# Four vectors of a tridiagonal step move to PSUM, two row broadcasts become transposes, one ScalarE product moves ahead of a root

**Profile.** One profiled execution on the slowest core, in us unless ns is written; L12 is line 12 of the kernel. 1 busy time (PEld: TensorE's weight loads), 2 busy tenths in 40 slices (PEclk: granted clock), 3 DMA queues, 4 the chain that ended last, 5 costly groups with the idle time before them and its releaser, 6 DMA issues.

```text
span 764.3 us, 14224 instructions; the slowest of 8 cores (761.7 to 764.3 us)
## 1 busy us (share of the span) xinstructions
PE 393.8 (52%) x2444; PEld 314.7 (41%) x2444; DVE 693.3 (91%) x4984; ACT 246.2 (32%) x965; POOL 280.2 (37%) x1166
## 2 busy tenths in 40 slices
PE   4882047776655544333225316620000179999996
PEld 3772046665544433222113215410000058877873
DVE  6788999999999999999998999999999848888883
ACT  1220023333333343334332219920000034454552
POOL 2551035655555555555552003320000014434432
PEclk9999999999999999999999999975555569999999
DMA  4000000000000000000000003300000001122111
GB/s 87 1 2 0 0 2 1 2 2 1 3 2 0 3 1 3 2 1 3 2 1 2 13 0 91 105 1 0 0 0 0 0 1 52 53 56 75 52 53 52
DMA packets 9406, 13.88 MB, mean 18 GB/s; under 512 B 2666, under 2 KB 3298, under 8 KB 9315
## 3 DMA queue, kind: packets, MB, share of 16 engines
q1 hardware_dynamic: 9315, 12.97, 6.3%
HBM read 9.03 MB, written 3.93 MB: 17 GB/s over the span
## 4 chain that ended last, share of the span: by engine, by line
DVE 51%; issue 22%; PE 20%; ACT 3%; DMA 2%; POOL 1%; DVEq 0%; POOLq 0%; ACTq 0%; SPq 0%
PE bank L1913 9%; DVE yv L873 3%; DVE F L906 2%; DVE dm L894 2%; DMA xin<-in_x_dram 2%; DVE av L864 2%; DVE F L901 2%; DVE sgh L857 2%; PE bank L1978 2%; DVE q L911 2%; DVE nw L898 2%; DVE lf L695 2%; DVE k L920 1%; DVE rv L882 1%; DVE qg L925 1%
## 5 line engine op out<-in xcount | busy, mean ns | idle before, releaser
L1405 ACT ACTIVATE sq<-bank 119x1 f32<-119x1 f32 (+58 forms) x118 | 19.5, 166 | 269.2 <-PE bank L1780 269.2
L1788 PE MATMUL bank<-F,yv 119*119 119x2 f32 (+58 forms) x236 | 42.8, 250 | 107.0 <-DVE yv L873 106.9
L1788 PEld LDWEIGHTS bank<-F,yv 119*119 119x119 f32 (+58 forms) x236 | 32.5, 192 | 128.2 <-DVE yv L873 128.1
L1760 PE MATMUL bank<-C,F 118*118 118x118 f32 (+58 forms) x236 | 53.5, 322 | 44.7 <-DVE F L901 44.5
L1699 POOL TENSOR_TENSOR outL<-outA,outH 121x512 fp32r<-121x512 f32 x16 | 20.7, 1291 | 135.4 <-DVE outH L424 135.4
L1599 POOL TENSOR_TENSOR colp<-LQ,RPS 118x1 f32<-118x1 f32 (+58 forms) x117 | 21.8, 187 | 110.5 <-ACT RPS L1367 110.5
L1760 PEld LDWEIGHTS bank<-C,F 118*118 118x118 f32 (+58 forms) x236 | 32.2, 191 | 54.8 <-DVE F L901 54.7
L1685 POOL TENSOR_TENSOR prn<-pr,rsum 128x512 f32<-128x512 f32 x32 | 33.2, 1057 | 55.9 <-DVE rsum L1315 55.9
L1768 PE MATMUL bank<-C,F 118*118 118x118 f32 (+58 forms) x236 | 51.4, 313 | 0.0
L1878 PE MATMUL bank<-C,ev 120*120 120x120 f32 x1 | 0.5, 456 | 86.2 <-DVE bi L971 86.2
L1784 PE MATMUL bank<-F,LQ 119*119 119x1 f32 (+58 forms) x236 | 40.5, 240 | 0.0
(11 more groups left out here) (552 smaller groups left out, 1824.2 us busy)
## 6 DMA issues: line engine op xcount, KB each, us to landing
xin<-in_x_dram SPq DMA_DIRECT2D x16, 240.0 KB, 2.9
xres<-in_x_dram SPq DMA_DIRECT2D x16, 240.0 KB, 3.0
out_dram<-res SPq DMA_DIRECT2D x16, 240.0 KB, 2.7
w_sb<-in_L_gnn_W_dram SPq DMA_DIRECT2D x2, 256.0 KB
C<-consts_dram SPq DMA_DIRECT2D x1, 326.0 KB, 4.3
gwb<-in_L_gnn_g_w_dram SPq DMA_DIRECT2D x1, 60.0 KB
thb<-in_L_gnn_th_w_dram SPq DMA_DIRECT2D x1, 60.0 KB
phb<-in_L_gnn_ph_w_dram SPq DMA_DIRECT2D x1, 60.0 KB
```

The lines of the kernel that those rows point to most:

```text
L1760: mm(bank[0][0:n, 0:n], spread(F[0:n, 3 * k + 4:3 * k + 5], n), ident[0:n, 0:n], start=True, stop=True).then_inc(s_row, 1)
L1788: mm(bank[4][0:m, k:k + 129:128], spread(yv[0:m, k:k + 1], m), F[0:m, 3 * k + 2:3 * k + 4], start=True, stop=True).then_inc(s_dy, 1)
```

**Old kernel.**

| what | us |
|---|---|
| median of 3 executions | 766.16 |
| lowest, highest | 765.86, 766.37 |
| span of the profiled execution, slowest core (no other time of it is recorded) | 764.3 |
| spans of the 8 cores in that execution | 761.7 to 764.3 |
| VectorE busy in that span | 693.3 |
| TensorE matmul busy | 393.8 |
| GpSimd busy | 280.2 |
| ScalarE busy | 246.2 |

**Task.**

```python
Lap = jnp.diag(degv) - A
Ln = dinv[:, None] * Lap * dinv[None, :]
_, U = jnp.linalg.eigh(Ln)
agg = jnp.einsum('vn,bvd->bnd', U, features)
h = jax.nn.relu(agg @ W1 + b1)
out = h @ W2 + b2
...                                   # non-local attention and batch norm give z
return jnp.einsum('nv,bvd->bnd', U, z) + z
```

**Modification.** The vectors `av`, `um` and `dm` become columns 1 to 3 of PSUM bank 7 (whose column 0 holds the product with `LQ`), and `sgh` becomes column 500 of bank 2; each is one column, used again in every step, where it was one SBUF column per step. The two broadcasts of a row, `rows` and `x_rows`, were matmuls with the identity and become transposes. On ScalarE, the product with the rows of p (`p_term`) comes before the root `sq` in each step instead of after it.

```diff
-        av = sb("av", P, STEPS)
-        sgh = sb("sgh", P, STEPS)
-        um = sb("um", P, STEPS)
-        dm = sb("dm", P, STEPS)
...
+            av, um, dm, sgh = bank[7][:, 1:2], bank[7][:, 2:3], bank[7][:, 3:4], bank[2][:, 500:501]
...
-                ch.mark(TS(sgh[0:m, c], DX[0:m, 2:3], 0.0, 0.5, ALU.is_lt, ALU.subtract))
+                ch.mark(TS(sgh[0:m], DX[0:m, 2:3], 0.0, 0.5, ALU.is_lt, ALU.subtract))
...
-                    ch.mark(STT(out=av[0:m, c], in0=x_(k - 1, m), scalar=DX[0:m, 1:2], in1=AX_[0:m, 0:1],
+                    ch.mark(STT(out=av[0:m], in0=x_(k - 1, m), scalar=DX[0:m, 1:2], in1=AX_[0:m, 0:1],
...
-                ch.mark(STT(out=SG[0:m, c], in0=sq[0:m, c], scalar=1e-9, in1=sgh[0:m, c], op0=ALU.max, op1=ALU.mult))
+                ch.mark(STT(out=SG[0:m, c], in0=sq[0:m, c], scalar=1e-9, in1=sgh[0:m], op0=ALU.max, op1=ALU.mult))
...
-                    STT(out=yv[0:m, c], in0=qg[0:m, k - 1:k], scalar=DX[0:m, 0:1], in1=av[0:m, c],
+                    STT(out=yv[0:m, c], in0=qg[0:m, k - 1:k], scalar=DX[0:m, 0:1], in1=av[0:m],
...
-                ch.mark(TT(um[0:m, c], yv[0:m, c], SB[0:m, c], ALU.mult))
+                ch.mark(TT(um[0:m], yv[0:m, c], SB[0:m, c], ALU.mult))
...
-                ch.mark(TT(dm[0:n, c], cols[0:n, c] if k > 0 else A1[0:n, n:n + 1], um[0:n, c], ALU.subtract))
+                ch.mark(TT(dm[0:n], cols[0:n, c] if k > 0 else A1[0:n, n:n + 1], um[0:n], ALU.subtract))
...
-                TT(F[0:n, 3 * k + 4:3 * k + 5], dm[0:n, c], rv[0:n, c], ALU.mult).then_inc(s_pg, 1)
+                TT(F[0:n, 3 * k + 4:3 * k + 5], dm[0:n], rv[0:n, c], ALU.mult).then_inc(s_pg, 1)
...
-                STT(out=x_(k + 1, n), in0=xms[0:n, c], scalar=nw[0:n, c], in1=um[0:n, c],
+                STT(out=x_(k + 1, n), in0=xms[0:n, c], scalar=nw[0:n, c], in1=um[0:n],
...
             for k in range(STEPS):
+                if k >= 1:
+                    p_term(k - 1)
                 act.wait_ge(s_dx, k + 1)
                 act.activation(sq[0:N - 1 - k, k:k + 1], bank[3][0:N - 1 - k, 3:4], ACT.Sqrt,
                                scale=4.0).then_inc(s_sq, 1)
...
-                if k >= 1:
-                    p_term(k - 1)
...
-                mm(bank[0][0:n, 0:n], spread(F[0:n, 3 * k + 4:3 * k + 5], n), ident[0:n, 0:n], start=True,
-                   stop=True).then_inc(s_row, 1)
+                pe.transpose(bank[0][0:n, 0:n], spread(F[0:n, 3 * k + 4:3 * k + 5], n), ident[0:n, 0:n]).then_inc(s_row, 1)
...
-                mm(RX[k % 2][0:n, 0:n], spread(F[0:n, 3 * k + 3:3 * k + 4], n), ident[0:n, 0:n], start=True,
-                   stop=True).then_inc(s_xrow, 1)
+                pe.transpose(RX[k % 2][0:n, 0:n], spread(F[0:n, 3 * k + 3:3 * k + 4], n), ident[0:n, 0:n]).then_inc(s_xrow, 1)
```

**Forecast.** The prediction took VectorE to bound the stretch. It credited 10 us from the holds and 2.5 us from the row broadcast, together about 13 us, and forecast 753 us, range 743 to 765.

**Outcome.** The kernel now needs 1.5% less time.

The changed kernel takes 754.69 us (754.50 to 755.78) against 766.19 us before in the same comparison: ratio 0.9854, 95% interval 0.9840 to 0.9868, 11.5 us less. The profiled execution spans 752.7 us on its slowest core (cores 750.3 to 752.7).

What follows compares the result with a forecast made beforehand.

Steps and rivals of the forecast that it cites:

- The main cause: At F and yv on VectorE: GpSimd's subtraction holds them; with dm and av in PSUM the hold vanishes, 10 us credited.
- the prediction's sum: Holds at F and yv: 5 us before the leaf, 6.4 and 2 us from 98 to 300 us, 13 us.
- three quarters: Share of 13 us credited, 10 us, since other two-SBUF-input operations stay and GpSimd's subtractions move earlier into them.
- The transposes: Row broadcast, two passes in 0.73 us: one pass less may give 0.1 us in some 25 steps, 2.5 us.
- no loss there: ScalarE's order: with the rows sooner, the product should be out of the way before the root's input arrives.
- The way to a slower time: VectorE writes to PSUM complete later: three pairs per step, 118 steps, 0.06 us each, 21 us, near 774 us; slower 0.14.

**Why the prediction was right.**

753 us was predicted, with a range of 743 to 765, and 754.69 us was measured.

**The main cause is the one named: VectorE is no longer held while GpSimd subtracts.** The prediction read the hold from F = dm * rv and from yv, which each ended within 0.02 us of GpSimd's matrix subtraction in a step of n = 114. With the four vectors in PSUM and nothing else changed the kernel took 754.36 us, 12.4 us less than before, and in the steps down to about n = 105 F fell from 310 to 151 ns and yv from 373 to 219 (medians). With only av and dm in PSUM, the vectors that these two read, it took 755.82 us, 10.6 us less; with only um and sgh 764.51 us, 1.9 us less, F and yv held as before. It is the number of tensors that an operation reads from SBUF that counts, not PSUM as such. With the transposes and the earlier product but no vector in PSUM (763.29 us) the first subtraction came earlier, and the hold left yv (0.22 us) and went to SG = sq * sgh (0.28 us); with um and sgh put into PSUM beside that (759.35 us) SG took 0.15 us under the same subtraction. The Trainium skill says the same ("SBUF — State Buffer", "Who interferes with whom"): a VectorE instruction with two SBUF inputs contends with a GpSimd instruction that reads SBUF; one with at most one SBUF input, outside VectorE's two-port modes, does not. The traces agree, F at 0.15 us under a subtraction of 0.42 us that before kept it for 0.31.

**The holds were larger than the prediction's sum.** It added up 13 us of holds at F and yv and credited three quarters, 10 us, for fear that operations which still read two SBUF tensors would be held instead. With only the four vectors moved, F, yv and SG became shorter by 10.5, 4.1 and 1.6 us over all the steps, 16.2 us, and the kernel by 12.4 us. The sum had left out SG and put F about 1.6 us too low (half of the 5 us of the first 17 steps and the 6.4 us from 98 to 300 us make 8.9). The share that came back was three quarters, but not for the reason given. qg, which reads two SBUF tensors, took 204 ns against 201 before. Part of the rest went into the writes to PSUM, 2.9 us; where the remainder went stays open.

**The transposes were sized about right:** 2.5 us forecast, 1.9 us measured, from 754.36 us with the vectors alone to 752.47 us with vectors and transposes. At n = 114 the broadcast takes one pass and 0.44 us instead of two and 0.73 (medians from n = 117 to 105: 0.51 and 0.71), and the weight load for the next product starts 0.13 us after the new x is written instead of 0.24 us. The gain is at the largest sizes: 0.12 us of a step from n = 118 to 105, 0.03 from 103 to 75, none below. This fits the room that VectorE leaves: before the change it was busy for 35.0 of the 44 us from 14 to 58 us, but for 100.0 of the 102 us from 98 to 200 us.

**The step that failed is "no loss there" for ScalarE's order.** The prediction asked only whether the earlier product would delay the root. It hardly does: the root started a median of 0.04 us after its input's product had ended, with either order, and 0.29 us at most with the product early. But the product also releases GpSimd's first subtraction, and at middle sizes that then lies over qg, which reads two SBUF tensors, instead of coming after it, where it meets yv, which now reads one. Between 190 and 282 us qg has a mean of 256 ns, against 201 with the root first, while VectorE sat idle for 0.0 us, with either order, before sgh, the operation that waits for the root. With the root put first again the changed kernel took 752.47 us, so this part of the change costs 2.2 us, or 2.8 us if each time is set against the kernel before of its own comparison (14.3 us less against 11.5). Over all the steps qg accounts for 1.6 us of it (25.6 against 24.0 us); where the rest lies stays open. The order is also why the stage from n = 75 to 45 gained next to nothing: 2.995 us a step against 3.005 before, but 2.928 with the root first.

The prediction had seen that the subtractions would move earlier into such operations, but took that off the vectors' credit instead of pricing it as a loss of the order. The 3 us that it held back are about what the order cost. No working stood behind the three quarters, so that this fits so well is luck; net of the loss the vectors gave 9.6 to 10.2 us against 10 credited.

**The parts do not add up on their own.** The vectors alone gave 12.4 us, and the transposes with the earlier product, without the vectors, 3.5 us; together they gave 11.5, not 15.9. Part of this is seen at yv: with the transposes and the earlier product it is free without any vector in PSUM (0.37 to 0.22 us at n = 114), and the vectors cannot free it again. No run put the earlier product alone into the kernel before.

**The way to a slower time did not come about.** A write to PSUM was to cost perhaps 0.06 us more in each of three dependent pairs per step, 21 us. From 98 to 300 us the writes of sgh and um lengthened by 7 and 8 ns (140 to 147, 148 to 156). From n = 118 to 105 the median distance between the starts of a pair was 0.26 us before and after the change for av and yv, 0.29 and then 0.30 for um and dm, and 0.29 and then 0.27 for dm and F. The Trainium skill ("Perfetto Trace Analysis", "Optimizing Scalar/DVE Operations") gives VectorE an access overhead of about 125 ns on PSUM against 60 ns on SBUF; for these one-column operations the traces show nothing of that size, and the measurement decides.

The sum: vectors 12.4 us, transposes 1.9 us, order minus 2.2 us, 12.1 us in all, against 11.5 us measured. What lies between is the 0.55 us by which the kernel before differed in the two comparisons, 766.74 and 766.19 us. The terms are differences of the same few times, so that they add up proves nothing further.

**What to carry to other kernels.**

Where a VectorE operation ends together with a GpSimd operation that ran beside it, count the tensors that it reads from SBUF. Here moving one of two to PSUM freed it, at some 8 ns for the write. Before an operation is pulled forward on a side engine, look at what it releases and which operations that will then lie over; here the product's being early was no gain, since what waited for it was a subtraction that then held VectorE. Parts of a change that sit in one patch can have opposite signs, here plus 12.4 and minus 2.2 to 2.8 us, and can remove the same wait twice.

**What the runs showed that was not expected.**

A held operation does not run its whole duration after the subtraction has ended. In the step of n = 114 before the change, F overlapped the subtraction by 0.30 us and grew by 0.16; SG, without vectors in PSUM, overlapped by 0.27 us and grew by 0.13; yv before the change overlapped by 0.35 and grew by 0.15; qg, after the change at n = 56, overlapped by 0.32 and grew by 0.15. Each ended within 0.02 us of the subtraction. So these holds cost 0.14 to 0.20 us less than the overlap in the timeline. Over all the steps of the kernel before, the 84 lengthened F each ended within 0.03 us of a subtraction's end and grew by 0.11 to 0.14 us less than they overlapped. An operation that starts late enough loses nothing: with no vector in PSUM and the subtraction moved, yv started 0.07 us before its end and took its free 0.22 us.
